# Lagging the down product of two gated expert stages by four steps in place of three

**Trace summary.** One profiled execution on the slowest core, in us unless ns is written; L12 is line 12 of the kernel. 1 busy time (PEld: TensorE's weight loads), 2 busy tenths in 40 slices (PEclk: granted clock), 3 DMA queues, 4 the chain that ended last, 5 costly groups with the idle time before them and its releaser, 6 DMA issues. The chain is left out here.

```text
span 1461.4 us, 23141 instructions
## 1 busy us (share of the span) xinstructions
PE 1311.1 (90%) x7572; PEld 999.5 (68%) x7572; DVE 1072.7 (73%) x2234; ACT 926.6 (63%) x1415; POOL 908.1 (62%) x690
## 2 busy tenths in 40 slices
PE   8789999897788887889869999998989699999998
PEld 7767787565465666746657787886366576878786
DVE  6635455797699999979767866776477688877765
ACT  4568888653787886657546665555657476655554
POOL 3168898400899999822037775665167487665665
PEclk9789999998999999899779999999999899999999
DMA  7021111000000000040033445433200254444442
GB/s 263 1 60 47 48 45 34 2 2 1 1 1 1 1 0 0 0 176 2 1 109 125 124 127 179 127 126 93 104 1 1 91 118 117 121 122 121 121 133 85
DMA packets 51576, 103.48 MB, mean 71 GB/s; under 512 B 6248, under 2 KB 10928, under 8 KB 49936
## 3 DMA queue, kind: packets, MB, share of 16 engines
q1 hardware_dynamic: 51472, 102.17, 23.1%
HBM read 99.99 MB, written 2.16 MB: 70 GB/s over the span
## 5 line engine op out<-in xcount | busy, mean ns | idle before, releaser
L1572 POOL TENSOR_TENSOR RA<-RW 128x1024 f32<-128x1024 f32 x128 | 246.7, 1965 | 88.3 <-ACT RW L1533 88.3
L900 ACT ACTIVATE PS<-PS 128x512 f32<-128x512 f32 (+1 forms) x260 | 151.1, 582 | 192.2 <-PE PS L680 191.4
L1007 POOL TENSOR_TENSOR l2f_hid_rest<-RW,l2f_hid_high 128x512 fp32r<-128x512 f32 x128 | 165.6, 1293 | 130.0 <-ACT l2f_hid_high L892 128.7
L1007 POOL TENSOR_TENSOR l3f_hid_rest<-RW,l3f_hid_high 128x512 fp32r<-128x512 f32 x132 | 170.9, 1298 | 89.4 <-ACT l3f_hid_high L892 85.7
L1007 POOL TENSOR_TENSOR l0f_hid_rest<-RW,l0f_hid_high 128x512 fp32r<-128x512 f32 x128 | 165.0, 1291 | 55.1 <-ACT l0f_hid_high L892 46.5
L960 DVE TENSOR_TENSOR RW<-RW,PS 128x512 f32<-128x512 f32 (+1 forms) x260 | 178.6, 687 | 10.4 <-ACT PS L900 1.5
L1603 PE MATMUL PS<-identf,RA 128*128 128x128 f32 x1024 | 139.9, 288 | 37.0 <-DVE RA L1494 32.6
L1603 PEld LDWEIGHTS PS<-identf,RA 128*128 128x128 f32 x1024 | 118.1, 147 | 72.7 <-DVE RA L1494 69.5
L1494 DVE SCALAR_TENSOR_TENSOR RA<-RA,RW,PS 128x1024 f32<-128x1024 f32 x128 | 157.0, 1277 | 11.0 <-ACT PS L1539 10.8
L1539 ACT ACTIVATE PS<-RA 128x1024 f32<-128x1024 f32 x128 | 130.0, 1026 | 54.2 <-DVE RA L1494 51.6
L960 DVE TENSOR_TENSOR RW<-RD,PS 128x512 f32<-128x512 f32 x128 | 88.0, 688 | 98.5 <-ACT PS L900 89.9
(11 more groups left out here) (386 smaller groups left out, 3309.7 us busy)
## 6 DMA issues: line engine op xcount, KB each, us to landing
RD<-l2f_kept SPq DMA_DIRECT2D x128, 256.0 KB, 3.6
RB<-l3f_kept SPq DMA_DIRECT2D x128, 256.0 KB, 3.7
RD<-l0f_kept SPq DMA_DIRECT2D x32, 256.0 KB, 3.2
RA<-in_w SPq DMA_DIRECT2D x2, 2048.0 KB, 11.2
RA<-in_wg SPq DMA_DIRECT2D x2, 1024.0 KB, 9.8
RA<-in_wu SPq DMA_DIRECT2D x2, 1024.0 KB, 11.8
RA<-in_wd SPq DMA_DIRECT2D x2, 1024.0 KB, 13.5
RC<-in_wg SPq DMA_DIRECT2D x1, 2048.0 KB, 8.0
```

The lines of the kernel that those rows point to most:

```text
L900: act.activation(gate, gate, e.func, bias=st.bias).then_inc(e.acted, 1)
L1007: pool.tensor_tensor(rest, hid, high, ALU.subtract).then_inc(e.hidden_ready, 1)
L1572: pool.tensor_tensor(*pair_scores(r, h), ALU.add).then_inc(added, 1)
```

**Old kernel.**

| what | value |
|---|---|
| measured time, median of 3 | 1465.33 us (1463.57 to 1465.74) |
| profiled execution, its own time | 1463.12 us |
| span of its profile | 1461.4 us |
| TensorE matmuls busy | 1311.1 us, 90% |
| VectorE busy | 1072.7 us, 73% |
| ScalarE busy | 926.6 us, 63% |
| GpSimd busy | 908.1 us, 62% |
| mean granted TensorE clock | 0.956 of full |

**Reference program.**

```python
# layer 2, for each of two groups (top 2 of 32 experts)
gate = jax.lax.ragged_dot(xs, wg, group_sizes)
up = jax.lax.ragged_dot(xs, wu, group_sizes)
ys = jax.lax.ragged_dot(jax.nn.silu(gate) * up, wd, group_sizes)
ys = ys * flat_w[order][:, None]
...
# layer 3, for each of 64 experts; cw is zero for tokens not routed to it
def body(acc, ws):
    wg, wu, wdn, cw = ws
    hmid = jax.nn.silu(x @ wg) * (x @ wu)
    return (acc + cw[:, None] * (hmid @ wdn), None)
y, _ = jax.lax.scan(body, jnp.zeros_like(x), (We_gate, We_up, We_down, w_dense.T))
shared = jax.nn.silu(hidden_states @ Ws_gate) * (hidden_states @ Ws_up) @ Ws_down
return y + shared
```

**Change tried.** Both calls of `Experts` pass `lag=4`; the class takes 3 when it is not given. All uses of `e.lag` in the functions above follow. Nothing else is changed: banks, slots and fixed step numbers stay.

```diff
-    ex = Experts(k, "l2f", passes, ACT.Silu, nm, ("RD", 0), later, parts=True)
+    ex = Experts(k, "l2f", passes, ACT.Silu, nm, ("RD", 0), later, parts=True, lag=4)
...
     ex = Experts(k, "l3f", [steps], ACT.Silu, sn, ("RB", 12288), later, parts=True,
-                 rest_at=[14336, 14848, 15360, 15872, 2560], by_block=True)
+                 rest_at=[14336, 14848, 15360, 15872, 2560], by_block=True, lag=4)
```

**Estimate beforehand.** TensorE was taken to bound both stages. About 5 us of inner stops and 1.1 us at the ends made 6 us at best; less 2 us for bunched work, net 4 us: 1461.3 us, range 1458.0 to 1465.5.

**After the run.** Change in run time: -0.4%.

The changed kernel took 1460.97 us (median of 13 runs, 1457.91 to 1466.64); the kernel before took 1466.60 us in 13 runs beside it. The ratio is 0.996 with a 95% interval of 0.9945 to 0.9974: 5.9 us faster, somewhere between 3.8 and 8.1. In a second series of 12 runs the changed kernel took 1461.59 us and the ratio was 0.9973 (0.9951 to 0.9995), 4.0 us. The profiled execution took 1460.38 us, its span is 1458.7 us.

What follows compares the result with a forecast made beforehand.

Steps and rivals of the forecast that it cites:

- What bounds the stages: Both expert stages: TensorE sets a step of 2.0 us and stops when the hidden tile's 3.3 us chain is delayed.
- the margin: Quiet steps at lag three: the down product comes a few tenths of a microsecond after the hidden tile's 3.3 us chain.
- The stops that vanish: TensorE's waits for hidden tiles inside both stages: eight of ten, about 5 us, should vanish with the extra 2.0 us step.
- The ends: Each stage's end: a fourth down product fills the wait, up to 0.67 us earlier, about 1.1 us for both.
- The charge for bunched work: VectorE in step six of a block: later sum, last stage's subtraction and stops returning as waits cost 2 us.
- The strongest way to the other side: Block boundaries: bunched VectorE and ScalarE work delays gate banks about 1 us each, giving 1468.5 us; chance of slower 0.07.
- The sum: Whole kernel: 6 us gained at best, 2 us taken back, net 4 us, giving 1461.3 us.

**Why the prediction was right in sign and range, and which terms of its sum were not.**

**The main cause.** Three things made the kernel faster: the extra step between a hidden tile and its down product hides GpSimd's bursts (1.7 us), one more down product fills the idle end of each stage (0.5 to 0.9 us), and the sum of a block is added one step later, away from an operation of 1.52 us that VectorE does for the routing (0.9 us). Together they account for 3.0 to 3.3 of the 5.9 us measured; the rest is not explained. In the traces layer 3's experts went from 299.5 to 297.5 us and layer 2's from 291.0 to 290.0 us; in a second pair of runs they went from 299.6 to 297.5 and from 292.1 to 289.0 us. Alone, the lag in layer 3 gave a ratio of 0.9987 (0.9969 to 1.0004) and the lag in layer 2 0.9994 (0.9976 to 1.0011), neither clear of noise, so the shares rest on the traces. About 1.7 us of it come from two stops of TensorE in layer 3, of 0.98 and 0.97 us, each of which shortened the stage by 0.83 us when it vanished. With the root on GpSimd cut from 2.93 to 0.43 us and lag three kept, both stops vanished and the stage was 1.6 us shorter.

**What bounds the stages: right, with one slip.** It was said that TensorE sets a step of 2.0 us and stops when the chain of 3.3 us behind the up product is delayed. With the lag of four every operation kept its duration (GpSimd's rest 1297 ns, VectorE's product 687 ns), and only the stops moved. The slip is the margin: it was said that with a lag of three the down product comes a few tenths of a microsecond after the chain. These rows of the kernel before follow one hidden tile through a quiet stretch, from VectorE's first product to the load for its down product three steps on:

```profile
1423.68 0.69 DVE L955 TENSOR_TENSOR RW<-RB,PS 128x512 f32<-128x512 f32 x1 [0.63 <-PE PS L680]
...
1425.48 0.62 ACT L892 ACTIVATE l3f_hid_high<-RW 128x512 fp32r<-128x512 f32 x1
...
1426.18 1.29 POOL L1007 TENSOR_TENSOR l3f_hid_rest<-RW,l3f_hid_high 128x512 fp32r<-128x512 f32 x1 [0.76 <-ACT l3f_hid_high L892]
...
1429.32 0.19 PEld L678 LDWEIGHTS PS<-l3f_hid_high,l3f_down_high 128*128 128x128 f32 x1
```

The chain takes 3.8 us, as ScalarE does the next gate's silu before it rounds, and the down product comes 1.85 us after its end. So lag three already hid small delays. GpSimd's burst of 2.93 us is longer than that margin, and it stopped TensorE for 0.98 us.

The Trainium skill, "Trainium Architecture — The Big Picture", section "The five engines, in one table", calls GpSimd two times slower than VectorE in streaming elementwise work; this case nearly agrees, 1298 against 687 ns, 1.9 times, for tiles of the same size.

**The stops that vanish: right mechanism, term too large.** The sum had eight inner stops for about 5 us, on the count that only one stop in each stage was its last down product. There were three true ones, 0.98 + 0.97 + 0.19 = 2.14 us, all in layer 3, and all three vanished; the 0.19 us gained nothing, since the lead of lag four was the same or 0.2 us smaller behind it, and the next wait for the gate bank had grown by 0.06 to 0.24 us. Each stage's end holds two stops (0.94 and 1.10, 0.94 and 1.16 us), not one, and since the gain at the ends was a term of its own, the two of 0.94 us were counted twice. Three more, of 0.35 us each, stand before the shared expert's down product and were the same with both lags, and with the root on GpSimd cut. They come where weights of 128 rows give way to weights of 64. The wait table named GpSimd as their releaser, though its tile was done 2.2 us earlier, and a total by releaser hid this; the list of single stops shows it. The Trainium skill, "TensorEngine Tiling (Array Packing)", section "Key Properties", says that changing the tiling mode drains TensorE; the place of the gaps agrees, 0.35 us at the change to 64 rows and 0.37 us at the change back, though no run here changed the rows alone.

**The ends: right in kind, somewhat large.** A gain of up to 0.67 us for a stage was expected from a fourth down product at the end, 1.1 us for both. In front of the last but one down product TensorE idled 0.94 us before and 0.26 us after in layer 3, and 0.94 and 0.27 us in layer 2. It shows at the start: in layer 2 the silu of step four followed that of step three by 2.06 us before and by 1.48 us after, since step three no longer has a down product. By step eleven 0.4 us of this was left, as small waits for the gate bank took the rest. In layer 3 from 0.1 to 0.5 us was left in three traces, since without the down product the gate product waits for its bank, 0.40 to 0.46 us.

**The charge for bunched work: wrong, in layer 2 even in sign.** 2 us were taken back because the block's sum is added a step later, where layer 3 also subtracts the next input, and for stops that return as waits on VectorE. In layer 3 nothing was lost to the moved sum: the lead that lag four had at the block's start was there after step six, to 0.05 us. In layer 2 the move was a gain. The addition left its place behind a comparison of 1.52 us, and the stops at a boundary fell from 1.66 to 1.22 us. With lag three and only the sum moved one step they were 1.21 us. Two boundaries make 0.9 us. The waits that returned on VectorE are those named above, at the stages' starts and behind the stop of 0.19 us. They only made those gains smaller.

**The strongest way to the other side** was that removed stops return as waits for the gate bank, and more. Those waits rose in layer 3 from 8.7 to 9.5 us while those for GpSimd fell by 2.8 us, so a part returned and most did not.

**The sum: near by luck.** The forecast was 5 us of inner stops, 1.1 us at the ends and a charge of 2 us, 4 us in all. In the same terms the traces show 1.7 us, 0.5 to 0.9 us, and a gain of 0.9 us where the charge was. One error of over 3 us and one of nearly 3 us cancel. The forecast time of 1461.3 us also started from 1465.3 us, while the kernel before took 1466.6 us in the runs beside the change.

The traces show 3.0 us in the first pair of runs (1.0 + 2.0) and 5.3 us in the second (3.1 + 2.2). Counted from each stage's step two, where both lags have done the same work, the change itself is worth an estimated 3.0 to 3.3 us: 0.4 + 0.9 in layer 2, and 1.7 to 2.0 in layer 3. In the first pair one wait in layer 2's second pass took 0.4 us of it, which may or may not belong to the later sum. In the second pair the kernel before ran its first steps of layer 2 for 6.0 us at a granted clock of 0.50 and not for 3.8 us, which cost it 1.0 us, and lag four was 0.8 us ahead in two other places, 0.4 us of it before the lag can matter. The times show 5.9 us (3.8 to 8.1) and 4.0 us (0.7 to 7.2). What the first series has beyond the stages is not explained by them. The parts that no kernel changed are the likely place, since the part ahead of the stages took from 726.5 to 735.1 us in eight traces; but this was not tied to the lag. Nor was the attention between the stages. It took 140.3 us before and 137.8 us after, but 137.8 us with lag three and 139.3 us with lag four when both were run again.

**What to carry to other kernels.**

Read single stops, not totals by releaser, before a longer lag is priced: only those that a delayed producer makes inside the loop vanish, the last but one shrinks by the work that is moved in front of it, and those at a change of the weights' rows stay. Count the margin between the producer's end and its consumer in a quiet step too (here 1.85 us): a burst stops the consumer only by what it has beyond that. A lag counter that also places other work (the copy, turn and addition of a sum) makes two changes at once, and moving that work alone may bring its part (here 0.9 us at the boundaries with the lag left at three). Where one program part varies by several microseconds from run to run, compare the changed stages in the traces step by step and let the times only bound the sum.

**What the runs showed of the hardware.**

Eight GpSimd operations on tiles of only 128x4 elements kept the next tile waiting for 2.93 us from the start of the first; the power took 1.02 us and the others 0.2 us each, 0.28 us from start to start, each waiting for the one before. That is over twice the 1.29 us of a subtraction on 128x512. The Trainium skill, "Perfetto Trace Analysis", section "GPSIMD Engine Instruction", advises timing GpSimd by the spacing of starts and not by the duration shown; here the spacing (0.28 us) was indeed longer than the duration (0.20 us).

The same code ahead of both stages took different times, and the granted clock differed with it. These are windows of the first 100 us of the kernel before and of the run with lag four in layer 2 alone (length, busy us and count of PE, PEld, DVE, ACT and POOL, granted clock, DMA share, GB/s):

```profile
0.00:60.00 60.00, 50.20 (x356) 46.46 (x357) 36.04 (x117) 29.71 (x36) 21.10 (x23) 0.94 0.45 161
60.00:100.00 40.00, 32.42 (x123) 24.73 (x123) 17.56 (x76) 22.38 (x37) 14.24 (x12) 0.75 0.18 44
```

```profile
0.00:60.00 60.00, 54.92 (x340) 51.94 (x340) 28.51 (x84) 26.07 (x30) 21.11 (x23) 0.80 0.46 160
60.00:100.00 40.00, 27.17 (x100) 20.63 (x101) 20.89 (x102) 18.64 (x30) 6.26 (x5) 0.66 0.20 35
```

At 0.80 in place of 0.94 fewer matmuls were done in 60 us (340 against 356) though TensorE was busy longer, and this trace reached the first changed stage 8.6 us later. From 780 to 1000 us and from 1190 to 1450 us, the steady parts of both stages, the clock was 1.00 in every trace. At the start of layer 2's experts, behind 8.8 us of idle TensorE, it was 0.50 for 3.8 us in one trace and for 6.0 us in another of the same kernel, and a matmul's weight load then followed the last by 0.43 us in place of 0.23 us.
